# Probabilities times values as three fp16 products, with new tables of turns

### What does this kernel compute?

```python
def _L0_attn_ref(x, Wq, bq, Wk, bk, Wv, bv, Wo, bo):       # 16 heads of 16
    q, k, v = (x @ W + b for W, b in ...)                   # q, k get rope
    scores = jnp.einsum('bshd,bthd->bhst', q, k) / jnp.sqrt(D)
    attn = jax.nn.softmax(jnp.where(causal, -jnp.inf, scores), axis=-1)
    out = jnp.einsum('bhst,bthd->bshd', attn, v).reshape(B, S, E)
    return out @ Wo + bo

x = x + _L0_attn_ref(_layernorm(x), ...)
x = x + _L0_xattn_ref(_layernorm(x), k, fside_S2_0, ctx_2048, ctx_2048, 8)
x = x + _L0_ffn_ref(_layernorm(x), gate_w, expert_gate_up, expert_down, ...)   # 16 experts, top 4
```

### What does the change do?

The transposed probabilities are copied times 1024 to fp16 (high part) by ScalarE, and VectorE subtracts that from the bank for the low part (`pl0` to `pl3`); the values are split in the same way (`vl`). The product of a head becomes three fp16 products. A bank of transposed probabilities is now released by VectorE's pass. The lists of turns of all five engines are replaced; `logits` waits for one more signal.

```diff
+PS = 1024.0
...
 TURNS = {
     "PE":
...
-        "Tq:6 t3:5 Tk:6 px:3 ga1:3 v:6 sc01:6 up0:3 sc23:6 up1:3 pt0:6 cv0:5 Th0:3 pt1:6 at0:6 cv1:5 cv2:5 t5:4 pt2:6 "
-        "Th1:3 at1:6 pt3:6 qk:7 at2:6 at3:6 ro:4 ga0:4 t2:6 cv3:5 t1:8 wo:6 dn:3 t4:5 Tq:7 t3:6 Tk:7 px:4 ga1:4 v:7 "
...
+        "pt2:6 t5:4 cv2:5 pt3:6 qk:7 Th1:3 ro:4 at2:6 at3:6 ga0:4 t1:8 t2:6 cv3:5 wo:6 dn:3 t4:5 Tq:7 Tk:7 px:4 t3:6 "
+        "ga1:4 v:7 sc01:7 up0:4 sc23:7 pt0:7 cv0:6 up1:4 pt1:7 pt2:7 cv1:6 t5:5 Th0:4 at0:7 at1:7 cv2:6 pt3:7 Th1:4 qk:8 "
...
     "DVE":
...
-        "mx1:6 pp:3 s20:3 unit:21 pw:3 mx2:6 ky:3 ag1:8 nr3:4 s21:3 mx3:6 gm0:5 k8:3 pe:3 ve1:8 gm1:5 ix:3 unit:22 hl0:3 "
-        "nr1:8 gm2:5 xl:4 sks:5 hl1:3 rcp:6 on:6 rc:7 lo2:6 gm3:5 rsum:7 r1:6 st2:6 tp:4 ag2:6 pk:4 ve2:6 tql:7 s10:4 "
...
+        "ve1:8 ky:3 unit:21 pl0:6 s21:3 pl1:6 gm0:5 lm:3 hl0:3 k8:3 gm1:5 unit:22 ix:3 gm2:5 xl:4 pl2:6 pl3:6 nr1:8 hl1:3 "
+        "rcp:6 on:6 rc:7 sks:5 lo2:6 gm3:5 r1:6 st2:6 ag2:6 ve2:6 tp:4 rsum:7 pk:4 mr:4 fin:3 nr2:6 tql:7 s10:4 tkl:7 "
...
-        v_sb = ring("v_ones", 2, [P, HEADS, HD + 1])
+        v_hl = [ring(f"v_ones_{n}", 2, [P, HEADS, HD + 1], F16) for n in ("hi", "lo")]
...
-        pT = ring("probs_t", 2, [P, QUADS, P])
+        pT = [ring(f"probs_t_{n}", 2, [P, QUADS, P], F16) for n in ("hi", "lo")]
...
-                        last = nc.tensor.matmul(bank("av")[:, h * (HD + 1):(h + 1) * (HD + 1)], pT[g % 2][:, s, :],
-                                                v_sb[row % 2][:, h, :], start=True, stop=True, skip_group_check=True)
+                        for a, b, first, end in products(True, True):
+                            last = nc.tensor.matmul(bank("av")[:, h * (HD + 1):(h + 1) * (HD + 1)], pT[a][g % 2][:, s, :],
+                                                    v_hl[b][row % 2][:, h, :], start=first, stop=end, skip_group_check=True)
...
-                nc.scalar.activation(v_sb[row % 2][:, :, 0:HD], bank("v")[:, 0:E].rearrange("p (h d) -> p h d", d=HD),
-                                     ACT.Copy, scale=1.0 / WS).then_inc(v_done.sem, 1)
+                nc.scalar.activation(v_hl[0][row % 2][:, :, 0:HD], bank("v")[:, 0:E].rearrange("p (h d) -> p h d", d=HD),
+                                     ACT.Copy, scale=1.0 / WS).then_inc(v_hi.sem, 1)
...
-                    nc.scalar.activation(pT[g % 2][:].rearrange("p s n -> p (s n)"), bank(f"pt{g}")[:], ACT.Copy)\
-                        .then_inc(pT_done.sem, 1)
+                    nc.scalar.activation(pT[0][g % 2][:].rearrange("p s n -> p (s n)"), bank(f"pt{g}")[:], ACT.Copy,
+                                         scale=PS).then_inc(pT_hi.sem, 1)
...
                 picked_done.wait(act, row - 2)
+                ex_done.wait(act, row - 2)
...
+            def probs_lo(g):
+                def piece(row):
+                    pT_hi.wait(dve, row, g + 1)
+                    nc.vector.scalar_tensor_tensor(out=pT[1][g % 2][:].rearrange("p s n -> p (s n)"), in0=bank(f"pt{g}")[:],
+                                                   scalar=PS, in1=pT[0][g % 2][:].rearrange("p s n -> p (s n)"),
+                                                   op0=ALU.mult, op1=ALU.subtract).then_inc(pT_done.sem, 1)
+                return piece
+
+            def v_lo(row):
+                v_hi.wait(dve, row)
+                nc.vector.scalar_tensor_tensor(out=v_hl[1][row % 2][:, :, 0:HD],
+                                               in0=bank("v")[:, 0:E].rearrange("p (h d) -> p h d", d=HD), scalar=1.0 / WS,
+                                               in1=v_hl[0][row % 2][:, :, 0:HD], op0=ALU.mult, op1=ALU.subtract)\
+                    .then_inc(v_done.sem, 1)
```

More of the change, by code:

```diff
@@ L401, in build @@
         qk_ready, v_ready = signal("qk_projected"), signal("v_projected")
-        qk_biased, v_done = signal("qk_copied"), signal("v_copied")
+        qk_biased, v_hi, v_done = signal("qk_copied"), signal("v_hi"), signal("v_copied")
         cos_done, sin_done, roped = signal("cos_done"), signal("sin_done"), signal("roped")
@@ L406, in build @@
         scored, maxed, exped = signal("scored", 2), signal("maxed", 4), signal("exped", 4)
-        probs_T, pT_done = signal("probs_transposed", 4), signal("probs_t_copied", 4)
+        probs_T, pT_hi, pT_done = signal("probs_transposed", 4), signal("probs_t_hi", 4), signal("probs_t_copied", 4)
         attended, recip_done, o_ready = signal("attended", 4), signal("recip_done"), signal("attn_out_ready")
@@ L1458, in _ @@
             for n in range(2):
-                nc.vector.memset(v_sb[n][:, :, HD:HD + 1], 1.0).then_inc(s_set, 1)
+                nc.vector.memset(v_hl[0][n][:, :, HD:HD + 1], 1.0).then_inc(s_set, 1)
+                nc.vector.memset(v_hl[1][n][:, :, HD:HD + 1], 0.0).then_inc(s_set, 1)
                 nc.vector.memset(terms[n][:, :, 3 * HD:ROWS], 0.0).then_inc(s_set, 1)
@@ L1468, in _ @@
                 "lo1": lhs1, "rc": rope_cos, "rsum": rope_sum, "tql": split_terms(0), "tkl": split_terms(1),
-                "rcp": recip, "on": attn_out, "lo2": lhs2, "r1": residual1, "sks": skip_sum,
+                "vl": v_lo, "rcp": recip, "on": attn_out, "lo2": lhs2, "r1": residual1, "sks": skip_sum,
                 "r2": residual2, "xl": moe_x_lo, "cg": shared_weight, "tp": top, "pk": top_rest, "lm": logit_max,
@@ L1480, in _ @@
             for g in range(QUADS):
-                pieces |= {f"mx{g}": row_max(g), f"gm{g}": gate_conv(g), f"kv{g}": products_kv(g)}
+                pieces |= {f"mx{g}": row_max(g), f"gm{g}": gate_conv(g), f"kv{g}": products_kv(g),
+                           f"pl{g}": probs_lo(g)}
             for c in range(2):
@@ L1489, in copies @@
             def copies(_):
-                dve.wait_ge(s_set, 12)
+                dve.wait_ge(s_set, 14)
                 dve.wait_ge(s_ident, 16)
@@ L1513, in _ @@
                 nc.vector.memset(bhh[n][:, P:], 0.0).then_inc(s_set, 1)
-            dve.wait_ge(s_set, 14)
+            dve.wait_ge(s_set, 16)
             ex_done.wait(dve, NB - 1)
```

### Where does the old version spend its time?

The page is one execution under the profiler, slowest core; times in us unless marked ns, Lnnn a source line. Parts: engine busy times, 40 slices in busy tenths (PEclk is TensorE's granted clock), DMA queues, the critical chain, the costliest instruction groups (busy, mean ns, idle before and its releaser), DMA issues.

```text
span 602.1 us, 18455 instructions
## 1 busy us (share of the span) xinstructions
PE 567.4 (94%) x5887; PEld 464.1 (77%) x5887; DVE 478.2 (79%) x1454; ACT 409.3 (68%) x1060; POOL 387.6 (64%) x419
## 2 busy tenths in 40 slices
PE   7889899999999999999999999997899999999991
PEld 3558679888898888888888889885678878887770
DVE  4658788878878688798877686777688899999993
ACT  4877876878768778787686866843266666666660
POOL 1147768879888787878787887777300355565562
PEclk9999999999999999999999999999999999999997
DMA  7826324243242331424221120111454578888863
GB/s 221 306 81 182 108 90 124 81 133 123 84 139 85 110 116 54 151 89 133 83 96 49 51 88 20 36 45 54 136 146 142 163 226 249 247 245 233 237 187 105
DMA packets 55680, 78.97 MB, mean 131 GB/s; under 512 B 7202, under 2 KB 46370, under 8 KB 55588
## 3 DMA queue, kind: packets, MB, share of 16 engines
q1 hardware_dynamic: 37300, 48.56, 26.3%
q0 software_dynamic: 6912, 18.88, 10.7%
q10 hardware_dynamic: 11376, 10.36, 5.0%
HBM read 44.48 MB, written 33.29 MB: 129 GB/s over the span
## 4 chain that ended last, share of the span: by engine, by line
PE 77%; issue 7%; POOL 6%; DVE 4%; ACT 3%; DMA 2%; POOLq 0%; DVEq 0%; ACTq 0%
PE ps L908 11%; PE ps L787 9%; PE ps L679 7%; PE ps L714 6%; PE ps L610 6%; PE ps L809 5%; PE ps L933 4%; PE ps L734 4%; PE ps L667 4%; PE ps L718 3%; PE ps L922 3%; PE ps L898 3%; POOL kv_lo L1648 2%; PE ps L650 2%; PE ps L640 2%
## 5 line engine op out<-in xcount | busy, mean ns | idle before, releaser
L1648 POOL TENSOR_TENSOR kv_lo<-kv,kv_hi 128x512 f16<-128x512 f32 x64 | 80.9, 1265 | 29.8 <-ACT kv_hi L1050 29.1
L1713 POOL DMA_INDIRECT toeplitz_lo<-y_slots,slots x44 | 42.3, 962 | 78.4 <-DMA y_slots<-kv 59.4
L908 PE MATMUL ps<-w_gate_up_hi,toeplitz_hi 128*128 x316 | 83.7, 313 | 2.2 <-DVE toeplitz_hi L1553 2.1
L1636 POOL TENSOR_TENSOR kv<-ctx_t_sb,v_t 128x512 f32<-128x512 f32 x60 | 64.9, 1090 | 16.0 <-ACT v_t L1040 15.9
L1680 POOL DMA_INDIRECT x_slots<-x_norm,slots x60 | 65.0, 1084 | 15.1 <-issue 14.5
L1020 ACT ACTIVATE probs<-ps,row_neg_max 128x128 f32<-128x128 f32 x256 | 71.5, 391 | 0.3 <-DVE row_neg_max L1223 0.3
L679 PEld LDWEIGHTS ps<-v_ones,probs_t 128*128 128x128 f32 x512 | 62.2, 192 | 2.2
L679 PE MATMUL ps<-v_ones,probs_t 128*128 128x17 f32 x512 | 60.7, 256 | 0.0
L714 PE MATMUL ps<-kv_hi,toeplitz_hi 128*128 128x128 f16 x256 | 56.3, 220 | 1.3 <-POOL kv_lo L1648 0.8
L1608 POOL TENSOR_TENSOR ln_rstd<-ln_var,minus_half 128x1 f32<-128x1 f32 x48 | 30.3, 632 | 40.9 <-DVE ln_var L1178 40.9
L1132 ACT ACTIVATE toeplitz_hi<-ps 128x256 f16<-128x256 f32 x79 | 30.1, 383 | 38.8 <-ACT stage L1151 17.0
(11 more groups left out here) (238 smaller groups left out, 2052.3 us busy)
## 6 DMA issues: line engine op xcount, KB each, us to landing
stage<-in_w_units SPq DMA_DIRECT2D x36, 512.0 KB, 3.8
x_slots<-zeros SPq DMA_DIRECT2D x15, 512.0 KB
toeplitz_hi<-x_slots SPq DMA_DIRECT2D x40, 128.0 KB
y_slots<-stage ACTq DMA_DIRECT2D x40, 128.0 KB
y_slots<-kv ACTq DMA_DIRECT2D x39, 128.0 KB
kv_hi<-x_slots SPq DMA_DIRECT2D x20, 128.0 KB, 2.9
x_slots<-zeros SPq DMA_DIRECT2D x1, 2432.0 KB
kv_lo<-x_slots SPq DMA_DIRECT2D x19, 128.0 KB
```

The source lines that it names most:

```text
L908: last = nc.tensor.matmul(psum[2 + t % 2][:, 0:2 * INTER], bxT[a][t % 2][:, kc, :], egu[b][:, bass.ds(e, 1), kc, :].rearrange("p a n -> p ...
L1636: nc.gpsimd.tensor_tensor(kv[g % 2][:], cs.broadcast_to([P, SIDE, SIDE, SIDE]), vs.broadcast_to([P, SIDE, SIDE, SIDE]), ALU.mult).then_inc ...
L1648: nc.gpsimd.tensor_tensor(flat(kvh[1][g % 2]), kv[g % 2][:].rearrange("p h j i -> p (h j i)"), flat(kvh[0][g % 2]), ALU.subtract).then_inc ...
L1713: pool.indirect_dma_start(out=yg[n][j], out_offset=None, in_=ybuf[0:(last_tile(row, j) + 1) * P], in_offset=bass.IndirectOffsetOnAxis(ap=s ...
```

### How fast was the old version?

| what | before |
|---|---|
| median of 3 runs | 606.02 us (604.3 to 606.83) |
| profiled execution, its time and its span | 603.87 us, 602.1 us |
| TensorE busy (weight loads, which overlap) | 567.4 us, 94% (464.1 us) |
| VectorE busy | 478.2 us, 79% |
| ScalarE busy | 409.3 us, 68% |
| GpSimd busy | 387.6 us, 64% |
| granted TensorE clock, mean | 0.993 |

### What was predicted before the run?

TensorE, busy 298.82 of 300 us, was taken to bound the sixteen attention rows; each row going from 24.46 to about 23.2 us gave 16 x 1.25 = 20 us less: 586 us, range 573 to 602 us.

### What happened to the run time?

The edit cost 4.4% of the run time.

The kernel after takes 632.65 us (median of 4 runs, 629.8 to 634.26) against 605.23 us: a ratio of 1.0445, 95% interval 1.0392 to 1.0498. It is slower by 27 us; the profiled execution's span is 632.5 us.

What follows compares the result with a forecast made beforehand.

Steps and rivals of the forecast that it cites:

- TensorE gives up 0.48 us in each of 64 groups, 31 us.: Attention's probabilities times values: twelve fp16 products take about 0.33 us against 0.81 in fp32, 1.9 us less per row.
- VectorE takes on 50 us.: Attention rows: low-part passes, 64 x 0.68 + 16 x 0.42 us, add 3.15 us a row, from 19.4 to 22.5.
- Some VectorE time lost beside GpSimd comes back.: VectorE in attention rows: some lost time should return, as tile_end means 290 ns against 175 at that width; no total given.
- The row goes to 23.2 us, a little above the fuller of two engines.: Attention row: from 24.46 to about 23.2 us, as two full engines feeding each other don't both stay full; 20 us less.
- The new lists let other products stand between a group's evacuation and its products, which hides the longer hand-over.: Attention groups: transposes and other products placed between evacuation and products hide the longer hand-over; no size of its own.
- The other side: VectorE becomes the bound, 612 us.: Attention rows: VectorE bounds in a fixed order, its waits stay, row grows to 24.8 us; slower was given 0.13.
- The tile stage stays.: The final tile stage, some 160 us, was taken as unchanged.

### Why was the prediction wrong?

The prediction was 586 us, faster; measured were 632.65 us, slower by 4.5%.

- *TensorE gives up 0.48 us in each of 64 groups, 31 us.* Right: twelve fp16 products take 0.31 us where the fp32 ones took 0.81, 32 us in all.
- *VectorE takes on 50 us.* Right: 42.5 + 6.8 = 49.3 us.
- *Some VectorE time lost beside GpSimd comes back.* Partly: the tile_end instruction fell from 290 to 223 ns, while the slot index rose from 294 to 430 ns and the cosine product from 715 to 928 ns. VectorE's total rose by 43.7 us (478.2 to 521.9), so some 6 us came back.
- *The row goes to 23.2 us, a little above the fuller of two engines.* This step failed. The row went from 24.46 to a mean of 26.4 us, with no engine full: from 100 to 400 us TensorE was busy for 268 us and VectorE for 255. In a row of 26.4 us that is 2.8 us in which TensorE stands idle, where the sum had allowed 0.8 us above TensorE's 22.4, and 23.6 us of work, 1.2 more than the 22.4. Before, TensorE at 99.6% meant that the order of the lists hid nearly every hand-over behind its work. That doesn't carry over to less work in another order; the sum bounded the row from below and was taken for the row.
- *The new lists let other products stand between a group's evacuation and its products, which hides the longer hand-over.* Right for part of it only: TensorE's wait for the new pass is 7.3 us in the kernel after and was 39.4 us with the split in the old lists. But the same lists made other waits, which the prediction put at nothing: alone, with the fp32 product, they took 649.12 us.
- *The other side: VectorE becomes the bound, 612 us.* The direction came true for another reason. With VectorE's new pass cut to 16 of 512 columns the kernel stayed at 634.31 us, so VectorE's load was not the bound.
- *The tile stage stays.* Right within 2 us (166.6 to 168.6).

The main cause is TensorE waiting in the order that the new lists fix. Ahead of the tile stage its idle time rose from 18.8 to 61.0 us, which outweighs the 32 us of work it gave up. Its clock took more: of those 32 us its busy time shows only 13.8, so 18 us went into slower work. The mean grant fell from 1.00 to 0.97 there; 3% of 464 us is 14 us, an estimate. The new lists with the fp32 product, where TensorE's work is that of before, show the same: a grant of 0.97 and 20.3 us more of busy time.

Where the waits come from is settled in part. Two holds in the new lists, both ahead of the second norm in one row of 31.15 us, were taken off together: the clears that SyncE issues in bunches ahead of weight loads, and the scatters that GpSimd runs ahead of that norm's root. This took the kernel from 632.65 to 619.4 us and the row to 24.69. With SyncE's list alone put back the row still took 28.84 us (the kernel 629.68), with GpSimd's alone 31.25 (628.56): 2.3 us off the row and nothing, against 6.5 us with both off. In that row the two hide each other: with the clears out of the way, TensorE waits 3.24 us behind GpSimd's scatters; with the scatters out of the way, 4.27 us for a norm of ScalarE's that stands behind the late weights; with both off, 0.72 us. The 628.56 us are a net sum, as GpSimd's whole old list made another row 8.5 us longer. With both off, cutting VectorE's pass gave another 9 us (610.45 us), where it had given nothing before.

The rest, 5 us above the kernel before and the whole of the 32 us that TensorE saved, lies in what was still new: the lists of TensorE, ScalarE and VectorE, most of GpSimd's, and the hand-overs between them. No run separated these. The traces name two candidates. TensorE's transposes wait for ScalarE's exponentials: 2.3 us in 4 places before, 9.8 in 15 after, 10.5 in 14 with the lists alone and 10.3 in 17 in the kernel of 610.45 us, but 2.3 in 2 with the split in the old lists; so this wait comes with the new lists. And in one row of 28 us of that kernel four scatters of GpSimd still stand ahead of a convolution operand for which ScalarE waits 4.71 us and, behind it, TensorE 3.12. What taking either off is worth wasn't measured.

The split wasn't free in the old order either: alone it took 646.52 us. Cutting its pass there gave 615.29 us, so 31 of its 40 us are the 0.68 us of VectorE that stand, 64 times, between transposes and products. That any order gives TensorE's 32 us back wasn't shown: none of the ten changed kernels beat the one before.

### What carries over to other kernels?

An engine that is busy for 99% of a stretch says that the others are hidden behind it, not that less work for it shortens the stretch: add up what each hand-over will take once it no longer hides, the new owner of a buffer's release included. Where every engine runs a fixed list, a wait in one list stops all that stands behind it. Two lists that hold up the same row may have to be mended together before either shows its worth: here 2.3 us and nothing off the row with one list put back, 6.5 us with both holds off.

### What did the runs show of the hardware?

TensorE's clock fell after a wait and stayed down while the work went on. The stretch of the long row after, columns as above:

```profile
155.00:158.00 3.00, 3.00 (x32) 2.84 (x30) 1.77 (x12) 0.99 (x2) 2.50 (x4) 1.00 0.99 237
158.00:161.20 3.20, 0.08 (x2) 0.00 (x0) 0.73 (x3) 0.79 (x1) 2.10 (x3) 1.00 1.02 377
161.20:163.40 2.20, 0.75 (x14) 0.69 (x14) 1.96 (x8) 1.32 (x3) 0.00 (x0) 0.64 0.60 223
163.40:166.00 2.60, 2.59 (x10) 1.58 (x11) 0.43 (x5) 2.16 (x4) 1.38 (x2) 0.50 0.00 0
166.00:170.00 4.00, 4.00 (x31) 2.08 (x30) 2.02 (x6) 2.62 (x7) 2.42 (x4) 0.67 0.00 0
```

TensorE worked for 0.08 of 3.2 us; the grant then fell to the lower level, 1.2 GHz (0.50 from 163.4 to 166 us), though TensorE was busy again. This wait was paid for twice.

VectorE's cosine product took 2.76 us once, where its median is 0.69. VectorE's and GpSimd's timelines after:

```profile
292.85 2.76 DVE L1211 TENSOR_TENSOR qk_roped<-qk_biased,trig_sb 128x512 f32<-128x512 f32 x1
```

```profile
292.81 0.65 POOL L1691 TENSOR_TENSOR skip_out<-ctx_t_sb,skip_sum 128x256 f32<-128x256 f32 x1
293.40 1.65 POOL L1642 TENSOR_TENSOR rope_sin<-qk_biased,trig_sb 128x256 f32<-128x256 f32 x2
```

By the profile GpSimd started 0.04 us ahead and ran three instructions back to back until 295.05 us; VectorE ended 0.56 us after that. The new pass, with one operand in PSUM, took 656 to 692 ns in all 64 places. By the Trainium skill (SBUF — State Buffer, section Who interferes with whom) a VectorE instruction with two SBUF inputs contends with a GpSimd instruction that reads SBUF, and issue order decides who waits; the trace agrees, with 2.76 us for the one that came second. It shows the other order too: where VectorE started 0.04 us ahead of GpSimd's sine product (13.10 and 13.14 us, and again 55.62 and 55.66), VectorE's product took 0.69 us and GpSimd's 1.35, where its median is 0.85.
